# A recurrent convolution and batch norm on one core: unpadded convolution operands, results written in place, and a later wait for the constants

### Which function is being tuned?

```python
def _gn(v, G=32, eps=1e-5):
    g = v.reshape(B_, G, C_ // G, H_, W_)
    return ((g - g.mean((2, 3, 4))) / sqrt(g.var((2, 3, 4)) + eps)).reshape(v.shape)

def _L0_conv_ref(x, conv_w, conv_b, h0):
    y = conv3x3(x, conv_w, padding=1) + conv_b          # 64 -> 192 channels
    f_gate, i_gate, h_tilde = split(y.reshape(B, T, 3 * HID, HT, WD), 3, axis=2)
    diff = f_gate - i_gate
    log_f = log_sigmoid(diff)
    log_i = log_f - diff
    log_values = concatenate([log_g(h0[:, None]), log_i + log_g(h_tilde)], axis=1)
    a_star = pad(cumsum(log_f, axis=1))                 # over the steps
    return exp(a_star + cumlogsumexp(log_values - a_star, axis=1))[:, 1:]

def _L1_conv_ref(x):
    m = x.sum(axis=1) != 0
    # mean and var per channel over the masked pixels of all images,
    # padded with pixel (0, 0) up to the largest count
    inv = 1.0 / sqrt(var + EPS)
    out = where(m[:, None], x * inv, x)                 # and pixel (0, 0) where padded
    return out

x = x + _L0_conv_ref(_gn(x), L0_conv_conv_w, L0_conv_conv_b, L0_conv_h0)
x = x + _L1_conv_ref(_gn(x))
```

### What was edited?

1. XH and XL lose their border of zeros: 32 instead of 34 elements to a row. The columns that each matmul streams are the same as before, since the taps at the border were cut already. Middle taps (dx = 0) now read and write one contiguous range; the others keep rows and columns, with a row pitch of 32 in the source. The two memsets of the borders go.
2. In the output stage the result is written over the group of x1 in its own slot. F and S hold the gains alone, Y is no longer a result buffer and takes two more groups fetched early, so that 20 groups are on the chip (KEPT = 20). A slot is fetched into again once its store has landed, and the fetch is issued three groups after that store (FETCH_LAG).
3. TensorE waits for the transfer of the constants before its step 2 instead of step 0.

```diff
--- before.py
+++ after.py
@@ -10,8 +10,6 @@
 
 SEQS, STEPS, CH, SIDE = 4, 64, 64, 32
 PX = SIDE * SIDE
-PAD = SIDE + 2
-PP = PAD * PAD
 HALF = PX // 2
 ROWS = SIDE // 2
 TAPS = 9
@@ -22,9 +20,10 @@
 LAST = 8
 RESIDENT = XRING + LAST
 LOOP_END = GROUPS - RESIDENT
-EARLY = 6
+EARLY = 8
 KEPT = RESIDENT + EARLY
 BLOCKS = 16
+FETCH_LAG = 3
 GN_EPS, BN_EPS = 1e-5, 1e-3
 XSCALE = 512.0
 WSCALE = 4096.0
@@ -139,8 +138,8 @@
         X = sb("X", [128, RESIDENT * TILES, PX])
         XA = sb("XA", [128, 2, PX])
         XN = sb("XN", [128, TILES, PX])
-        XH = sb("XH", [128, 2 * TILES, PP], f16)
-        XL = sb("XL", [128, 2 * TILES, PP], f16)
+        XH = sb("XH", [128, 2 * TILES, PX], f16)
+        XL = sb("XL", [128, 2 * TILES, PX], f16)
         F = sb("F", [128, TILES, PX])
         S = sb("S", [128, TILES, PX])
         Tc = sb("Tc", [128, TILES, PX])
@@ -180,7 +179,7 @@
         sums = ctx.enter_context(nc.psum_tensor("sums", [128, HALF], f32))
         stat = ctx.enter_context(nc.psum_tensor("stat", [128, HALF], f32))
 
-        names = """consts_in h0_in weights_in bias_in prep zeroed xl_zeroed transposed split_ready h_init
+        names = """consts_in h0_in weights_in bias_in prep zeroed scales_set transposed split_ready h_init
             xn_ready xh_ready xl_ready conv_done f_done hid_done g_ready fh_ready h_ready x1_ready
             bn1_done bn2_done pairs_ready swapped link ve_ready power_done
             columns r_ready y_ready sums_done mask_ready ym_ready sq_done stored
@@ -189,7 +188,7 @@
         s = {n: sem(n) for n in names}
         loaded = [sem(f"loaded{n}") for n in range(XRING)]
         mask_out = [sem(f"mask_out{p}") for p in range(2)]
-        out_stored = [sem(f"out_stored{n}") for n in range(4)]
+        out_stored = [sem(f"out_stored{n}") for n in range(KEPT)]
         masks_in, spread_again_in = sem("masks_in"), sem("spread_again_in")
         back_in = [sem(f"back_in{n}") for n in range(KEPT)]
 
@@ -203,9 +202,9 @@
 
         spread = wst[:, 0:BLOCKS, :].rearrange("p (v c) o -> p v c o", v=4)
 
-        def results(p):
-
-            return (F[:, :, :], S[:, :, :], Y[:, 0:TILES, :], Y[:, TILES:2 * TILES, :])[p % 4]
+        def gains(p):
+
+            return (F, S)[p % 2]
 
         def group_at(p):
 
@@ -218,7 +217,9 @@
 
             return (XN[:, :, :].rearrange("p k x -> p (k x)"), XA[:, :, :].rearrange("p k x -> p (k x)"),
                     flat(XH)[:, 0:TILES * PX], flat(XL)[:, 0:TILES * PX],
-                    Tc[:, :, :].rearrange("p k x -> p (k x)"), H[:, :, :].rearrange("p k x -> p (k x)"))[n]
+                    Tc[:, :, :].rearrange("p k x -> p (k x)"), H[:, :, :].rearrange("p k x -> p (k x)"),
+                    Y[:, 0:TILES, :].rearrange("p k x -> p (k x)"),
+                    Y[:, TILES:2 * TILES, :].rearrange("p k x -> p (k x)"))[n]
 
         def x1_flat(p):
 
@@ -300,7 +301,7 @@
         const = lambda column, width: staying[:, column - C_STAY:column - C_STAY + width]
         once = X[:, TILES * (RESIDENT - 1) - 1, 0:C_STAY]
         WT = TILES * (RESIDENT - 1)
-        inner = lambda t, g, k: t[:, TILES * g.slot(2) + k, :].rearrange("p (a b) -> p a b", b=PAD)[:, 1:1 + SIDE, 1:1 + SIDE]
+        tile_of = lambda t, g, k: t[:, TILES * g.slot(2) + k, :]
         square = lambda ap: ap.rearrange("p (a b) -> p a b", b=SIDE)
         halves = lambda ap: ap.rearrange("p (a b) -> p a b", b=HALF)
         rows_of = lambda image: slice(CH * image, CH * (image + 1))
@@ -417,23 +418,28 @@
 
             sp.dma_start(MA[:, :, :], mask_dram.rearrange("(s q) r x -> (q r) s x", q=BLOCKS)).then_inc(masks_in, 16)
 
+            for n in range(6, 8):
+                sp.wait_ge(s["sq_done"], NT - TILES * (7 - n))
+                fetch_early(n)
+
             def fetch_x1(p):
-                sp.wait_ge(s["t_done"], TILES * (p - KEPT + 1))
+                sp.wait_ge(out_stored[p % KEPT], 32 * (p // KEPT))
                 sp.dma_start(x1_flat(p), x1_dram[group_at(p)]).then_inc(back_in[p % KEPT], 16)
 
             def put(p):
                 sp.wait_ge(s["out0_ready"], p + 1)
                 sp.wait_ge(s["out1_ready"], p + 1)
                 for image in range(2):
-                    sp.dma_start(images_of(out_v, At(None, group_at(p)), image), results(p)[rows_of(image)])\
-                        .then_inc(out_stored[p % 4], 16)
+                    sp.dma_start(images_of(out_v, At(None, group_at(p)), image),
+                                 x1_flat(p)[rows_of(image)].rearrange("c (k x) -> c k x", k=TILES))\
+                        .then_inc(out_stored[p % KEPT], 16)
 
             for p in range(GROUPS):
-                if p + KEPT < GROUPS:
-                    fetch_x1(p + KEPT)
                 put(p)
-            for stored in out_stored:
-                sp.wait_ge(stored, 32 * (GROUPS // 4))
+                if 0 <= p - FETCH_LAG < GROUPS - KEPT:
+                    fetch_x1(p - FETCH_LAG + KEPT)
+            for n, stored in enumerate(out_stored):
+                sp.wait_ge(stored, 32 * len(range(n, GROUPS, KEPT)))
 
         @block.tensor
         def _(pe):
@@ -448,16 +454,19 @@
                 for n, (wpart, xpart, tap) in enumerate(PASSES):
                     if n == TAPS:
                         wait(pe, s["xl_ready"], g.value(TILES, TILES))
-                    ky, kx = divmod(tap, 3)
-                    top, bottom = int(h == 0 and ky == 0), ROWS - int(h == 1 and ky == 2)
-                    left, right = int(kx == 0), SIDE - int(kx == 2)
+                    dy, dx = tap // 3 - 1, tap % 3 - 1
+                    top, bottom = int(h == 0 and dy < 0), ROWS - int(h == 1 and dy > 0)
+                    left, right = max(0, -dx), SIDE - max(0, dx)
+                    first = SIDE * (top_row + top + dy)
                     for k, from_half, to_half in ((0, 0, 0), (0, 1, 1), (1, 0, 1), (1, 1, 0)):
                         to = pair[rows_of(to_half), k * HALF:(k + 1) * HALF]
-                        source = (XH, XL)[xpart][rows_of(from_half), TILES * g.slot(2) + k, :]
-                        last = mm(square(to)[:, top:bottom, left:right],
-                                  wst[rows_of(from_half), TAPS * wpart + tap, outs],
-                                  source.rearrange("p (a b) -> p a b", b=PAD)[
-                                      :, top_row + top + ky:top_row + bottom + ky, left + kx:right + kx],
+                        to = to[:, SIDE * top:SIDE * bottom]
+                        source = (XH, XL)[xpart][rows_of(from_half), TILES * g.slot(2) + k,
+                                                 first:first + SIDE * (bottom - top)]
+                        if dx:
+                            to = square(to)[:, :, left:right]
+                            source = square(source)[:, :, left + dx:right + dx]
+                        last = mm(to, wst[rows_of(from_half), TAPS * wpart + tap, outs], source,
                                   start=(n == 0), stop=(n == len(PASSES) - 1))
                 last.then_inc(s["conv_done"], 1)
 
@@ -503,8 +512,9 @@
                                                    ident16[:, :])
             last.then_inc(s["transposed"], 1)
             pe.wait_ge(s["weights_laid"], 1)
-            pe.wait_ge(s["consts_in"], 16)
             for n in range(GROUPS + 2):
+                if n == TILES:
+                    pe.wait_ge(s["consts_in"], 16)
                 step(At(None, n))
 
 
@@ -551,7 +561,7 @@
                     return
                 wait(act, s["xn_ready"], g.value(TILES, k + 1))
                 wait(act, s["conv_done"], (g + -2).value(4, 4))
-                nc.scalar.activation(inner(XH, g, k), square(XN[:, k, :]), ACT.Copy).then_inc(s["xh_ready"], 1)
+                nc.scalar.activation(tile_of(XH, g, k), XN[:, k, :], ACT.Copy).then_inc(s["xh_ready"], 1)
 
             def forget(g, h):
 
@@ -635,16 +645,16 @@
                 for k in range(TILES):
                     n = TILES * p + k
                     act.wait_ge(s["bc2_done"], n + 1)
-                    if k == 0 and p >= 4:
-                        act.wait_ge(out_stored[p % 4], 32 * (p // 4))
-                    nc.scalar.activation(results(p)[:, k, :], conv[:, n % 3, :], ACT.Identity,
+                    if p >= 2:
+                        act.wait_ge(s["t_done"], TILES * (p - 2) + k + 1)
+                    nc.scalar.activation(gains(p)[:, k, :], conv[:, n % 3, :], ACT.Identity,
                                          scale=kept_of(g, k, coef_c), bias=kept_of(g, k, coef_a))\
                         .then_inc(s["gain_ready"], 1)
 
             def add_mean(p):
 
                 act.wait_ge(s["t_done"], TILES * (p + 1))
-                at = results(p)[:, 1, :]
+                at = x1_tile(p, 1)
                 nc.scalar.activation(at, at, ACT.Identity, bias=kept_of(At(None, group_at(p)), K_MEAN + 1))\
                     .then_inc(s["out1_ready"], 1)
 
@@ -659,16 +669,16 @@
```

(17 more changed lines are left out.)

### What did one profiled run look like?

How to read it: one execution, slowest core, us unless ns; L and a number is a source line. 1 busy time by engine, 2 the same in 40 slices (tenths; PEclk the granted TensorE clock), 3 DMA queues, 4 the chain that set the end, 5 groups by cost and what they waited for, 6 DMA issues and landing times.

```text
span 1940.2 us, 65708 instructions
## 1 busy us (share of the span) xinstructions
PE 1715.3 (88%) x28468; PEld 838.8 (43%) x28468; DVE 1627.7 (84%) x2759; ACT 1208.7 (62%) x1220; POOL 822.3 (42%) x535
## 2 busy tenths in 40 slices
PE   4999999999999999999999999999999993343444
PEld 2555555555555555555555555555555551000000
DVE  5788888888988988898889888989989876666667
ACT  3566666666666666666666666666666654666677
POOL 3555555555555555555555555555555541000000
PEclk9999999999999999999999999999999995555555
DMA  8354444444444444444444444445333215999999
GB/s 175 89 133 132 133 132 132 132 132 132 132 121 130 128 129 128 127 132 132 132 132 131 131 128 130 130 129 126 90 89 89 57 67 175 407 424 423 423 360 299
DMA packets 100245, 317.96 MB, mean 164 GB/s; under 512 B 11104, under 2 KB 45024, under 8 KB 86688
## 3 DMA queue, kind: packets, MB, share of 16 engines
q1 hardware_dynamic: 100000, 314.13, 53.5%
HBM read 191.92 MB, written 122.16 MB: 162 GB/s over the span
## 4 chain that ended last, share of the span: by engine, by line
PE 81%; DMA 11%; ACT 4%; SPq 1%; DVE 1%; issue 1%; POOL 0%; ACTq 0%; POOLq 0%; DVEq 0%
PE conv L457 78%; DMA out_dram<-Y 5%; PE sums L472 3%; DMA out_dram<-S 3%; DMA out_dram<-F 2%; ACT Y L640 1%; DMA staying<-in_table 1%; ACT S L640 1%; SPq L428 1%; DVE Y L935 0%; ACT Y L648 0%; ACT S L648 0%; ACT F L640 0%; DMA MB<-mask_dram 0%; ACT F L648 0%
## 5 line engine op out<-in xcount | busy, mean ns | idle before, releaser
L457 PE MATMUL conv<-XH,wst 64*64 64x496 f16 (+3 forms) x18432 | 1059.8, 378 | 5.9 <-DMA staying<-in_table 5.9
L457 PEld LDWEIGHTS conv<-XH,wst 64*64 64x64 f16 x18432 | 536.7, 107 | 507.6 <-issue 59.5
L680 POOL TENSOR_TENSOR X<-X,H 128x1024 f32<-128x1024 f32 x128 | 360.8, 2819 | 704.9 <-DVE H L796 704.9
L457 PE MATMUL conv<-XL,wst 64*64 64x496 f16 (+3 forms) x9216 | 545.7, 378 | 0.1
L457 PEld LDWEIGHTS conv<-XL,wst 64*64 64x64 f16 x9216 | 270.7, 107 | 232.3 <-issue 2.3
L572 ACT ACTIVATE S<-conv,both 128x1024 f32<-128x1024 f32 x128 | 154.1, 1204 | 312.1 <-PE conv L457 307.4
L562 ACT ACTIVATE F<-conv,both 128x1024 f32<-128x1024 f32 x128 | 154.1, 1204 | 282.5 <-PE conv L457 282.5
L812 DVE SCALAR_TENSOR_TENSOR Y<-MB,Y 128x1024 f32<-128x1024 f16 x128 | 286.1, 2273 | 1.7 <-DMA MB<-mask_dram 1.7
L528 PE MATMUL conv<-MA,wst 32*128 32x512 f16 x256 | 131.1, 616 | 159.3 <-ACT Y L640 74.4
L671 POOL TENSOR_TENSOR XL<-XN,XH 128x1024 f16<-128x1024 f32 x128 | 260.9, 2062 | 6.9 <-ACT XH L554 6.9
L791 DVE TENSOR_TENSOR Tc<-Tc,S 128x1024 f32<-128x1024 f32 x128 | 156.8, 1225 | 91.0 <-ACT Tc L573 91.0
(11 more groups left out here) (117 smaller groups left out, 1264.7 us busy)
## 6 DMA issues: line engine op xcount, KB each, us to landing
X<-in_x SPq DMA_DIRECT2D x128, 512.0 KB, 6.4
x_dram<-X SPq DMA_DIRECT2D x52, 1024.0 KB, 5.8
X<-x_dram SPq DMA_DIRECT2D x34, 1024.0 KB, 12.6
XA<-in_x SPq DMA_DIRECT2D x128, 256.0 KB, 7.3
MB<-mask_dram SPq DMA_DIRECT2D x128, 256.0 KB, 4.0
out_dram<-Y SPq DMA_DIRECT2D x64, 512.0 KB, 8.0
out_dram<-F SPq DMA_DIRECT2D x32, 512.0 KB, 7.9
out_dram<-S SPq DMA_DIRECT2D x32, 512.0 KB, 8.0
```

The costliest lines, as they stand in the source:

```text
L457: last = mm(square(to)[:, top:bottom, left:right], wst[rows_of(from_half), TAPS * wpart + tap, outs], source.rearrange("p (a b) -> p a b", ...
L680: nc.gpsimd.tensor_tensor(at, at, pixels(H, h), ALU.add).then_inc(s["x1_ready"], 1)
```

### How fast was the old version?

| | |
|---|---|
| time, median of 3 | 1940.58 us (1939.33 to 1941.81) |
| time of the profiled execution | 1941.99 us |
| its span | 1940.2 us |
| TensorE matmul busy | 1715.3 us (88%) |
| VectorE busy | 1627.7 us (84%) |
| ScalarE busy | 1208.7 us (62%) |
| GpSimd busy | 822.3 us (42%) |
| DRAM read / written | 191.92 MB / 122.16 MB |

### What happened to the run time?

The edit saved 2.8% of the run time.

| | before | after |
|---|---|---|
| time, median | 1940.93 us (4 runs) | 1885.34 us (4 runs, 1884.77 to 1887.86) |
| ratio, 95% interval | | 0.9717 (0.9700 to 0.9734) |
| span of the profiled execution | 1940.2 us | 1883.0 us |
| its time | 1941.99 us | 1884.77 us |

A forecast was written before the change was run, and what follows sets the result against it. TensorE's rate was taken to bound the convolution; transfers, then ScalarE and stores, the output stage. Gains of 3 us (start), 17 (output stage) and 6 (convolution) sum to 26 us, giving 1914 us, range 1890 to 1931.

The forecast's parts named there:

- the weight given to the convolution: Convolution, middle taps made contiguous: 28 us if row breaks cause the non-column time, put at one in four, entered as 6 us.
- 12 ns of each four matmuls: Convolution on TensorE: 217 ns per four against an estimated 205 ns of columns; about 12 ns, 85 us over 6912 of them.
- one chance in four: Convolution: chance that row breaks cause the 12 ns and contiguous middle taps lose it, 2304 x 12 ns = 28 us.
- breaks between rows: Convolution operands: possible cause of the 12 ns per four matmuls, which contiguous middle taps would lose; 28 us, one in four.
- The start: Before the first matmul: weights are laid at 23.7 us but it waits for constants until 27.1 us; about 3 us go.
- The output stage: Last 20 stores back to back, 44 reads instead of 46: 24 us early at full rate, entered as 17 us.
- The doubt: Output stage's tail: DMA busy share is 0.96 at 290 GB/s, so stores alone may not reach 423; 17 us entered.
- The way to slower: Output stage: refetches wait for stores, SyncE issues in order; 0.7 us gaps in 44 pairs lose 31 us, giving 1952 us.

### Why was the prediction right on the start and on the size of the output stage, and wrong on the convolution?

**The main cause of the result** is the layout of the convolution's operands, and in it the middle taps (dx = 0, three of the nine): the convolution gave 36 of the 57 us between the profiled spans. With the padded operands put back and all else kept the kernel took 1920.4 us, against 1885.3 for the whole change. In the padded layout the image began at element 1 of rows of 34, and 34 is even, so each of the rows of 32 float16 values that a middle tap read began at an odd element and touched 17 aligned pairs (4 bytes) where 16 would do. TensorE paid for 34 columns in each row: 16 rows x 2 columns at 2.4 GHz are 13.3 ns, and a set of four matmuls (one tap, on the four quadrants) took 230 ns before and 216 after. The middle taps are 2304 such sets, so 2304 x 13.1 ns (15.7 rows on average) = 30 us; in the trace the intervals between the starts of their sets add up to 32.0 us less. Those of the side taps (the other six) add up to 6.9 us less, and more long pauses between sets take 3 back. The side taps' part is not explained by pairs, of which they touch as many as before. The same pairs in source and sums, but beside middle taps that read one range, took 215.1 and 217.5 ns, where they had taken 219.2 and 216.7, so the surplus isn't the side taps' own alignment alone. That it is spill-over from the slow middle sets is likely and not shown.

**The step that failed** is the weight given to the convolution. The prediction reckoned that 12 ns of each four matmuls were not columns, gave contiguous middle taps one chance in four of losing them, at 28 us for all, and so entered 6 us (a quarter of 28 is 7). It came out at 36. With the 28 us entered in full the forecast would have been about 1892 us. Two things were wrong:

- *The size and the place of the surplus.* It was taken as one even 12 ns. It is mainly three things: 2.5 ns in every set, 6.7 ns in side taps of 16 rows, where 31 elements are paid as 32, and 13.3 ns in middle taps. The trace of before had told them apart: in its view by form, middle matmuls of 480 columns took 377 ns and side matmuls of 496 columns 378. 16 columns fewer should be 6.7 ns less; that they weren't says that a middle tap carried 6 ns more than a side tap. And 512 columns took 14 ns more than 496, twice what 16 columns cost. So a cost that only middle taps had was plain to see, and one chance in four was too low. The prediction looked at one mean over all taps.
- *The reason.* The prediction asked whether breaks between rows cost the time. They do not. With gaps kept (pitch 34) and the rows moved to start at element 0 the kernel took 1885.1 us, the same as contiguous. With contiguous rows that started at element 1 it took 1886.2. Of the middle taps only those are slow whose rows start odd in a strided read.

The price that fits the times: a row costs two columns for each aligned pair that it touches, in the source (pairs of 4 bytes) or the sums (pairs of 8 bytes), whichever touches more. Side taps cut to rows of 30, with 16 pairs left in the source of the left ones and in the sums of the right ones, gave nearly nothing: 1882.9 us. Cut to 30 so that both had 15 pairs, they took 202.5 ns a set instead of 216, and the kernel 1826.4 us.

On the pages: the Trainium skill, in "PSUM — Partial Sum Buffer", section "Specifications (TRN2)", says that PSUM has lines of 8 bytes and that any pattern that isn't contiguous slows matmuls significantly. The unit of two float32 sums agrees with the runs: right taps of 30 elements with 15 pairs in the source, whose sums touched 16, still cost 216 ns a set, counted with the set behind them, and with 15 pairs in source and sums they took 202.5. The rest of the sentence is too wide for this case: source and sums in rows of 30 with gaps between them ran at the rate of contiguous ones (363 ns for 480 columns in both shapes). The Trainium skill, in "SBUF — State Buffer", section "Door 1: The DMA port swizzle (why `[64,N]` ≈ `[32,N]`)", gives 16 bytes as the line in which successive reads go at full rate. Here rows that straddled such lines at a pitch of 68 bytes lost nothing, and what counted on the source side was 4 bytes.

**What was right.**

- *The start.* It forecast 3 us from the later wait for the constants, and the first matmul moved from 27.14 to 23.64 us. It kept those 3.5 us, since TensorE all but never stops until the stage ends.
- *The output stage, its reason in full and its size in part by luck.* It forecast 17 us, and it gained 17.8. The reason held: with a limit of four groups between computing and stores put back, the kernel took 1897.9 us, 12.6 more, with the tail again at 283 to 288 GB/s; the two reads fewer are the other 5. But the size was a sum at full rate, cut down for a doubt. The sum was 268 us for 108 groups, and with its start at 1644 us it gives an end at 1912, 28 us early, where the prediction wrote 1915 and 24. The doubt, whether stores alone could reach the full rate, was unfounded: they ran at 418 GB/s. The full rate was missed elsewhere: from the first store at 1603.67 us to the end it took 279.3 us. The transfers ran at 120 and 311 GB/s from 1600 to 1620 us and at 387 in the next 20, as no read is issued until four groups are stored. At 423 GB/s those windows lack (303 + 112 + 2 x 36) x 10 / 423 = 11.5 us, of which 3.7 lie before the first store; some 3 us more go in the last 23 us, which ran at 362 GB/s. So two misses, the doubt and the slow beginning, about cancelled. Before, reads began at once, and the first 20 us ran at 227 and 368 GB/s.
- *The way to slower.* It was feared that reads that wait for stores would leave gaps. A store now lands 16 us after its issue (8 before), but the transfers stayed at 423 GB/s from 1640 to 1820 us, so no gap arose.

**What stays open.** The price of a row in pairs fits all middle taps, the side taps of 31 and both kinds of 30 elements. It does not say why the side sets of the padded kernel ran 7 us longer in all, nor why a dense source under rows of 31 sums cost 16 us (1901.5 us, a single execution). A mechanism inside TensorE was not seen: pairs are a count that fits the times.

### What carries over to other kernels?

In a strided float16 read by TensorE count pairs, not elements: start each row at an even element and give it an even length, in the source and in the sums, or read it as one range; here an even start was worth 13 to 14 ns of 230 in each set of four matmuls of 16 rows. Where the taps are clipped at the border anyway, padding isn't needed, and here it moved every row to an odd start. Before forecasting a layout's effect, set the forms of the profile against each other: two forms whose difference is not their columns at the granted clock name the cost, and a mean over all of them hides it. And in a stage bound by transfers let the other engines run as far ahead as the slots allow, so that the tail isn't bound by them.

### What did the runs show of the hardware?

- Rows of 31 elements cost TensorE as much as rows of 32: 216 ns for four matmuls of 16 rows, from an even or an odd element, and 202.5 ns for 30 with even starts in source and sums. With an odd start on one of the two sides, rows of 30 cost as much as 32 (a right set and the left one behind it, 431.7 ns).
- Rows of 32 float16 elements that start odd cost about 34 each (229 to 234 ns, by place); as one contiguous range from an odd element 217.9 ns.
- Four matmuls on the quadrants, with their weight loads, run back to back at 2.5 ns above their columns (215.8 ns for 512 columns at 2.4 GHz).
